# The last stage of a two-layer Fourier kernel in another order: filters of eight images, the first scalar chain ahead of the last filter, and sums moved between engines

## The chip, the cores and the metric

The kernel runs on the eight cores of one Trainium2 chip. Each core has a matrix engine (TensorE, PE in the rows), a vector engine (VectorE, DVE), an engine for functions of one variable (ScalarE, ACT), GpSimd (POOL) and a queue of transfers issued by SyncE (SP). They run their own instruction lists and wait for each other by semaphores. Each core works on one of the eight samples of the batch and none talks to another. The metric is the device time in microseconds of the slowest core.

## The reference

Two layers, each adding to its input a convolution of its group-normed self. The first is a full spectral convolution over 32 channels. The second is a small attention block, whose end is the part that matters here:

```python
def _inorm(x, w=None, b=None):           # per image of 128 x 128
    mu = jnp.mean(x, axis=(-2, -1), keepdims=True)
    var = jnp.var(x, axis=(-2, -1), keepdims=True)
    y = (x - mu) * jax.lax.rsqrt(var + EPS)
    ...
def _fno_layer(x, conv_w, skip_w, oh, ow, inner_norm=False, act=False):
    skip = jnp.einsum('bixy,oi->boxy', x, skip_w)
    ...
    xf = _spectral_conv(x, conv_w, oh, ow)   # rfft2, low modes times weights, irfft2
    if inner_norm:
        xf = _inorm(xf)
    y = xf + skip
    if act:
        y = jax.nn.gelu(y, approximate=False)
    return y
...
a = _inorm(p + xa, attn_w, attn_b)
an = _inorm(a, norm2_w, norm2_b)
m = _fno_layer(an, m0cw, m0sw, H, W, inner_norm=True, act=True)
m = _fno_layer(m, m1cw, m1sw, H, W, inner_norm=True, act=False)
out = _inorm(m, mon_w, mon_b) + a
```

One sample is 32 channels, so one core has 32 images of 128 x 128 here, with a spectrum of 128 x 33 kept modes each.

## The kernel before

All is float32 and written out by hand: each engine has its list, and semaphores (`wait_ge`, `then_inc`) order them. No planner is involved. The 32 images go in eight quads of four (`m` is 0 to 7).

The last stage, from about 376 us on, does the two last `_fno_layer`s and the last norm. Its loop has steps `s`, in which every engine does the piece of another quad:

- TensorE turns the spectrum of quad `s` back, rows first (L1203) and, after ScalarE's copy of that half result (L1496), columns (L1207). VectorE adds the skip (L1822), ScalarE takes the Gelu (L1500), TensorE begins the forward transform of the result (L1398), and ScalarE or VectorE copies those waves (L1195).
- When the waves of a part (`PARTS`, of eight images, the last two of four) are there, TensorE ends the transform (L300 to L303), ScalarE copies one half of the spectrum (`VU3`, L1513) and VectorE multiplies it with the weights m1 (`filtered`, L1715 to L1719). `conv1` (`D3`) is then the filtered spectrum.
- ScalarE also squares the images for their variance (L1508, one per image, with the accumulated sum read out behind each) and the filtered spectra for their energies (`square_filtered`, L1489). VectorE sums those squares (`energies`, L1735) and the products of filtered and unfiltered spectra (`shared`, L1725, L1730).
- VectorE computes `residual(m)` (L1705), which is `p + xa` scaled and added to the layer's input, for each quad.

The two norms of the last layer are not computed on images. Mean, variance, energy and covariance of an image follow from sums: TensorE adds each over the 128 partitions (`image_sums`, L1366 to L1370, and `spectral_sums`, L1376 and L1378), and VectorE makes one scale for the convolution, one for the skip and one constant per image of them, in some twenty operations on 128 x 16 values: `before_root`, `between_roots` and `behind_roots`. ScalarE's square root (`root_of`, L1484) stands between them twice. This chain runs twice, for `GROUPS` of 16 images each: I call them the first and the second chain.

Behind a chain `last_spectrum` (L1811 to L1815) puts the scaled spectrum together in pieces of four or eight images, and TensorE turns each quad back again: `last_rows` (L1203), ScalarE's `last_half` (L1532), `last_columns` (L1425). ScalarE scales the images for the skip (`skip`, L1525). In `finish` VectorE adds that to the residual (L1874; GpSimd does so for the last three quads, L1250) and adds the columns (L1880), and SyncE stores the quad. `keep_clock(bank, n)` multiplies a constant with 512 columns of constants `n` times, into a bank that nobody reads (L308).

## Time and profile before

| | us |
|---|---|
| median of the runs before | 454.11 |
| three runs | 453.26, 454.17, 454.11 |
| the profiled execution | 453.26 |
| its span on core 2, the slowest | 451.1 |
| spans of all cores | 435.9 to 451.1 |

| engine, core 2 | busy us | share of the span |
|---|---|---|
| TensorE | 332.7 | 74% |
| VectorE | 306.1 | 68% |
| ScalarE | 160.5 | 36% |
| GpSimd | 74.3 | 16% |

The profile is of one execution, and times in it count from the span's start. Shares are means over stages that differ: transfers keep the first 220 us busy, and in the last 75 us, of which the change is part, they stand almost still until the stores. What counts there is which engine waits for which. In a time line, `[1.46 <-ACT bulk L1513]` behind a row says that the engine was idle for 1.46 us ahead of it, and what ended that. `x4` says that four such instructions were merged. PEclk is the clock that TensorE was granted, 1.00 being 2.4 GHz and 0.50 the lower level of 1.2 GHz.

### The profile page before, as it was taken

The numbers are of one execution on the slowest core, as the hardware profiler recorded it, in microseconds if no ns is written. First come the engines' busy times: TensorE is split into PE (matmuls) and PEld (weight loads), VectorE is DVE, ScalarE is ACT, GpSimd is POOL, SyncE is SP. The second block draws the span as 40 slices with busy tenths as digits, with TensorE's granted clock in tenths as the row PEclk, the third lists the DMA queues.
The fourth block names the chain that finished last, engine by engine and source line by source line (L and its number), as shares of the span: only waits on it lengthen the run. The fifth ranks groups of instructions, "written<-read, shape, count | busy, mean of one in ns | idle before, by whom it ended". The sixth has DMA issues, their size and how long they took to land. (4 is left out here: it accounts for less than half of the span.)

```text
span 451.1 us, 11061 instructions; the slowest of 8 cores (435.9 to 451.1 us)
## 1 busy us (share of the span) xinstructions
PE 332.7 (74%) x4674; PEld 209.0 (46%) x4674; DVE 306.1 (68%) x658; ACT 160.5 (36%) x484; POOL 74.3 (16%) x43
## 2 busy tenths in 40 slices
PE   0589574555554567879595998989999969997576
PEld 0564232223232234445263874444565655776443
DVE  2669678436699886576637759952264677877987
ACT  3663111101111112122037326653463322666454
POOL 1000000000000039980094000005600000200004
PEclk9999889979999999898987788855688875899599
DMA  8999999999999999999800310731127000000004
GB/s 233 340 347 332 342 342 342 318 337 339 339 344 339 341 340 334 336 328 344 286 8 0 110 32 3 168 70 48 49 76 199 13 1 0 1 1 1 0 9 180
DMA packets 22273, 85.43 MB, mean 189 GB/s; under 512 B 1680, under 2 KB 10000, under 8 KB 13904
## 3 DMA queue, kind: packets, MB, share of 16 engines
q1 hardware_dynamic: 21136, 80.18, 53.5%
q10 hardware_dynamic: 1088, 4.54, 3.3%
q8 instruction: 37, 0.61, 0.6%
q14 instruction: 12, 0.10, 0.1%
HBM read 78.43 MB, written 6.29 MB: 188 GB/s over the span
## 5 line engine op out<-in xcount | busy, mean ns | idle before, releaser
L485 PE MATMUL banks<-bulk 128*32 128x256 f32 x1040 | 76.0, 411 | 68.2 <-issue 35.7
L292 POOL TENSOR_TENSOR bulk<-coef,cst 128x1024 f32<-128x1024 f32 x33 | 64.7, 2003 | 257.2 <-DVE coef L725 164.0
L556 ACT COPY bulk<-banks 64x128 f32<-64x128 f32 x130 | 35.3, 271 | 149.0 <-PE banks L466 148.2
L619 DVE TENSOR_TENSOR twin<-banks,cst 128x512 f32<-128x512 f32 x65 | 44.9, 690 | 57.0 <-PE banks L485 56.3
L485 PEld LDWEIGHTS banks<-bulk 128*32 128x32 f32 x1040 | 32.4, 114 | 95.1 <-issue 45.1
L622 DVE TENSOR_REDUCE mixed<-twin 128x64 f32<-128x512 f32 x65 | 67.5, 1038 | 2.2
L466 PE MATMUL banks<-cst,bulk 128*64 128x128 f32 x520 | 45.6, 297 | 2.8 <-issue 1.8
L466 PEld LDWEIGHTS banks<-cst,bulk 128*64 128x64 f32 x520 | 29.2, 143 | 31.5 <-issue 27.1
L821 PE MATMUL banks<-bulk 32*32 32x256 f32 x1056 | 36.6, 501 | 6.2 <-issue 4.4
L828 ACT COPY bulk<-banks 128x512 f32<-128x512 f32 x46 | 25.8, 588 | 29.0 <-PE banks L821 28.9
L828 DVE COPY bulk<-banks 128x512 f32<-128x512 f32 x20 | 13.8, 691 | 19.2 <-PE banks L821 19.2
L1203 PE MATMUL banks<-cst,bulk 128*64 128x128 f32 x256 | 22.9, 335 | 4.1 <-DVE bulk L1815 3.2
L1203 PEld LDWEIGHTS banks<-cst,bulk 128*64 128x64 f32 x256 | 19.6, 216 | 12.0 <-issue 7.6
L821 PEld LDWEIGHTS banks<-bulk 32*32 32x32 f32 x1056 | 14.2, 141 | 20.9 <-issue 15.3
L1264 PE MATMUL banks<-bulk,probs 128*32 128x128 f32 x512 | 20.9, 332 | 0.0
L800 DVE TENSOR_TENSOR bulk<-bulk,g_both 128x1024 f32<-128x1024 f32 x18 | 20.6, 1220 | 0.1
L1264 PEld LDWEIGHTS banks<-bulk,probs 128*32 128x32 f32 x512 | 17.8, 135 | 3.6 <-issue 2.3
L394 PE MATMUL banks<-cst,mixed 128*32 128x128 f32 x512 | 16.1, 281 | 0.3 <-DVE xs L737 0.3
L394 PEld LDWEIGHTS banks<-cst,mixed 128*32 128x32 f32 x512 | 14.1, 112 | 3.5 <-issue 2.0
L1250 POOL TENSOR_TENSOR xs<-xs,bulk 128x512 f32<-128x512 f32 x3 | 5.1, 1713 | 52.0 <-DVE bulk L1815 52.0
L456 PE MATMUL banks<-cst,bulk 128*128 128x130 f32 x64 | 10.2, 337 | 2.7 <-DVE bulk L610 2.7
L886 PE MATMUL banks<-bulk 128*32 128x256 f32 x144 | 11.7, 441 | 0.0
(335 smaller groups left out, 505.0 us busy)
## 6 DMA issues: line engine op xcount, KB each, us to landing
bulk<-in_w SPq DMA_DIRECT2D x64, 1024.0 KB, 14.4
xs<-in_x SPq DMA_DIRECT2D x4, 512.0 KB, 9.0
g_d<-mixed ACTq DMA_DIRECT2D x4, 512.0 KB, 4.0
mixed<-g_d SPq DMA_DIRECT2D x4, 512.0 KB, 8.9
mix_d<-twin SPq DMA_DIRECT2D x8, 256.0 KB, 2.3
mixed<-mix_d SPq DMA_DIRECT2D x4, 512.0 KB, 7.4
out<-bulk SPq DMA_DIRECT2D x8, 256.0 KB, 2.3
bulk<-in_weights ACTq DMA_DIRECT2D x1, 1120.0 KB, 13.0
```

The costliest lines, as they stand in the source:

```text
L292: return nc.gpsimd.tensor_tensor(table_of(f).rearrange("p (m k) -> p m k", k=KQ), coef[:, f * 2 * NH:(f + 1) * 2 * NH].unsqueeze(2).broadc ...
L394: last = nc.tensor.matmul(image(bank, k)[at:at + 32, :], dv[:, b, NIM * (2 * p + e) + k, first:first + 32], rhs[:, c * N:(c + 1) * N], sta ...
L466: last = nc.tensor.matmul(spec_bank(j)[64 * f:64 * f + 64, 0:2 * PAIRS], waves[:, at:at + 2 * T], K("along_y")[:, (2 * f + e) * P:(2 * f + ...
L485: last = nc.tensor.matmul(bank[32 * q:32 * q + 32, b * KY * T:(b + 1) * KY * T], operands[:, at:at + 4 * KY], weights_of(j)[:, k * KY * T: ...
L556: last = nc.scalar.copy(x_tiles[rows, j % XTILES, :, f, :], spec_bank(j)[rows, 0:2 * PAIRS].rearrange("p (m a) -> p m a", a=2))
L619: tt(t.rearrange("p (s k o) -> p s k o", s=SETS, k=KY), ps[4 + j % 4].rearrange("p (s k o) -> p s k o", s=SETS, k=KY), K("own_ky").unsquee ...
L622: nc.vector.tensor_reduce(dv[:, :, :, j], t.rearrange("p (s k o) -> p s o k", s=SETS, k=KY), AX.X, ALU.add).then_inc(d_ready, 1)
L800: return tensor_tensor(prod[n % PBUFS].rearrange("p (n s) -> p n s", s=T), src[:, j, :].unsqueeze(1).broadcast_to([P, NH, T]), by_head.uns ...
L821: last = nc.tensor.matmul(ps[2 * unit(f, half) + k][32 * q:32 * q + 32, 0:256], XU3[32 * r:32 * r + 32, f, :], table_of(f)[32 * r:32 * r + ...
L828: copy(slot(f).rearrange("p (n r c) -> p r n c", n=8, r=Q)[:, 2 * half:2 * half + 2], ps2[unit(f, half)].rearrange("p (r x) -> p r x", r=2 ...
L1203: last = nc.tensor.matmul(image(ps[m % 2], k)[64 * c:64 * c + 64, :], s, K(name), start=True, stop=True, tile_position=(0, 64 * c))
L1264: last = nc.tensor.matmul(ps[6][32 * i:32 * i + 32, 0:P], probs[:, n * T:(n + 1) * T], slot(f)[:, n * P:(n + 1) * P], start=(n == 0), stop ...
```

## The change

It works in the last stage alone, and adds one small constant.

- The last two filters, of four images each, become one of eight (`PARTS`).
- VectorE does the first chain (`before_root`, `between_roots`) without the third part's sums in it, then the last filter, then `behind_roots`; those sums follow later, between pieces of `last_spectrum`.
- ScalarE squares the images of the last two quads later: two images of quad 6 behind the third part's copy, the other six behind the first chain's second root. A square root of a small constant loads the root's table earlier. ScalarE also takes over the square of the symmetrised column (`square_herm`) and the energies of the last part, with the accumulated sum (`energies_of_last`).
- VectorE's `herm_energy` shrinks to one operation, and the chains lose two: the variance is scaled in the addition that follows, and the covariance is read from its bank in the multiplication that uses it (with the new constant `w_twice`).
- Residuals move forward, so that none is left in the second chain; two additions of `finish` (`add_skip`) stand there instead.
- TensorE gets a `keep_clock` behind the last transform, and in the last rows and columns the second chain's sums follow rows 2 instead of columns 0, and columns 3 stand ahead of rows 4.
- ScalarE copies the halves (`last_half`) ahead of the scalings (`skip`) for the first three quads.

```diff
-        PARTS = (0, 8, 16, 24, 28, T)
+        PARTS = (0, 8, 16, 24, T)
...
-        after_at = {4 + 2 * c + 1: c for c in range(3)}
-        after_at[QUADS + 2] = NPARTS - 2
+        after_at = {4 + 2 * c + 1: c for c in range(FIRST_PARTS)}
+        RESIDUALS = ((), (), (1,), (2,), (3, 4), (5,), (6,), (7,))
+        square_no = lambda c: c + 1 + (c >= FIRST_PARTS) + (c == NPARTS - 1)
...
+                pe.wait_ge(v_ready, QUADS - 1)
+                keep_clock(ps[2], CLOCK4)
                 image_sums(1)
                 last_rows(0)
                 last_rows(1)
                 last_columns(0)
+                last_rows(2)
                 spectral_sums(1)
-                for m in range(2, QUADS):
+                last_columns(1)
+                last_rows(3)
+                last_columns(2)
+                last_columns(3)
+                last_rows(4)
+                for m in range(5, QUADS):
                     last_rows(m)
                     last_columns(m - 1)
...
+                def energies_of_last():
+                    for i in range(PARTS[NPARTS - 1], T):
+                        last = nc.scalar.activation(A3[:, 1:MF, i], D3[:, 1:MF, i], ACT.Square, accum_out=e_rows[:, i:i + 1])
+                    last.then_inc(conv1_sq, 1)
+
+                def square_herm(g):
+                    act.wait_ge(herm4_ps, g + 1)
+                    nc.scalar.activation(herm_sq[:, GROUPS[g]], energy_bank[g][:, 0:GROUPS[g].stop - GROUPS[g].start], ACT.Square).then_inc(conv1_sq, 1)
...
                 for s in range(QUADS + 3):
+                    if s == QUADS:
+                        square_herm(0)
...
+                    if s == QUADS + 1:
+                        nc.scalar.activation(tiny[:, :], stat[:, 0:1], ACT.Sqrt, scale=0.0)
+                        square_filtered(2)
+                        root_of(0, 0)
                     if s in part_at:
...
+                    if s == QUADS:
+                        square_images(QUADS - 2, 0, 2)
+                root_of(0, 1)
+                square_images(QUADS - 2, 2, NIM)
+                square_images(QUADS - 1, 0, NIM)
+                square_herm(1)
+                energies_of_last()
...
                 act.wait_ge(scales, 2)
+                last_half(0)
                 skip(0)
-                last_half(0)
+                last_half(1)
                 skip(1)
-                last_half(1)
+                last_half(2)
                 root_of(1, 0)
+                last_half(3)
                 skip(2)
-                last_half(2)
                 root_of(1, 1)
-                last_half(3)
                 skip(3)
...
                     if s == QUADS + 1:
                         before_root(0)
-                        shared(after_at[s])
-                        between_roots(0, [lambda: energies(after_at[s])])
-                    elif s == QUADS + 2:
-                        behind_roots(0)
-                        dve.wait_ge(scales, 2)
-                        dve.wait_ge(o_mul, 1)
-                        last_spectrum(0, 0)
-                        shared(after_at[s])
-                        energies(after_at[s])
-                        last_spectrum(0, 1)
+                        between_roots(0)
...
+                behind_roots(0)
+                dve.wait_ge(scales, 2)
+                dve.wait_ge(o_mul, 1)
+                last_spectrum(0, 0)
+                last_spectrum(0, 1)
+                shared(2)
+                energies(2)
+                last_spectrum(0, 2)
+                shared(3)
+                herm_energy(1)
                 shared_rows(1)
...
                 before_root(1)
-                residual(QUADS - 2)
+                add_skip(0)
                 between_roots(1)
-                residual(QUADS - 1)
+                add_skip(1)
                 behind_roots(1)
```

Three places, as the programs have them. Lines of the changed program are counted in it, some two to thirty later than before.

TensorE, from the last part's transform (L300 to L303) to the second chain's sums, before:

```order
L303 MATMUL banks<-bulk,cst 128x132
L1366 MATMUL banks<-bulk,cst 128x16
L1368 MATMUL banks<-m_sq,cst 128x16
L1370 MATMUL banks<-bulk,cst 128x16
L1203 MATMUL banks<-cst,bulk 64x128 x16
L1425 MATMUL banks<-bulk,cst 128x512
L1376 MATMUL banks<-e_rows,cst 128x16
L1378 MATMUL banks<-cov_rows,cst 128x16
L1203 MATMUL banks<-cst,bulk 64x128 x8
L1425 MATMUL banks<-bulk,cst 128x512
```

and now:

```order
L303 MATMUL banks<-bulk,cst 128x264
L308 MATMUL banks<-cst 128x512 x2
L1368 MATMUL banks<-bulk,cst 128x16
L1370 MATMUL banks<-m_sq,cst 128x16
L1372 MATMUL banks<-bulk,cst 128x16
L1205 MATMUL banks<-cst,bulk 64x128 x16
L1427 MATMUL banks<-bulk,cst 128x512
L1205 MATMUL banks<-cst,bulk 64x128 x8
L1378 MATMUL banks<-e_rows,cst 128x16
L1380 MATMUL banks<-cov_rows,cst 128x16
L1427 MATMUL banks<-bulk,cst 128x512
L1205 MATMUL banks<-cst,bulk 64x128 x8
```

Two products of constants stand behind the transform, and rows 2 (x8) ahead of the second chain's sums.

ScalarE, from the waves of quad 6 (L1195) to the first chain's roots (L1484), before:

```order
L1195 COPY bulk<-banks 128x3x132
L1508 ACTIVATE twin,m_sq<-bulk 128x128 x4
L1513 COPY bulk<-banks 128x33x8
L1195 COPY bulk<-banks 128x3x132
L1508 ACTIVATE twin,m_sq<-bulk 128x128 x4
L1513 COPY bulk<-banks 128x33x4
L1489 ACTIVATE bulk<-bulk 128x33x8
L1484 ACT_TABLE_LOAD
L1484 ACTIVATE bulk<-bulk 128x16
L1513 COPY bulk<-banks 128x33x4
L1484 ACTIVATE bulk<-bulk 128x16
```

and now:

```order
L1197 COPY bulk<-banks 128x3x132
L1543 COPY bulk<-banks 128x33x8
L1513 ACTIVATE twin,m_sq<-bulk 128x128 x2
L1197 COPY bulk<-banks 128x3x132
L1537 ACT_TABLE_LOAD
L1537 ACTIVATE tiny<-stat 128x1
L1499 ACTIVATE bulk<-bulk 128x33x8
L1494 ACTIVATE bulk<-bulk 128x16
L1543 COPY bulk<-banks 128x33x8
L1494 ACTIVATE bulk<-bulk 128x16
L1513 ACTIVATE twin,m_sq<-bulk 128x128 x6
L1508 ACTIVATE herm_sq<-banks 128x16
```

The copy of the third part (33x8) now follows the waves directly, six squares of images (`m_sq`) come behind both roots, and the table is loaded ahead of the third part's square.

VectorE, behind the first piece of the scaled spectrum (its last row, 1x4, is L1815), before:

```order
L1815 TENSOR_TENSOR bulk<-bulk 1x4
L1725 TENSOR_TENSOR bulk<-bulk 128x33x4
L1730 TENSOR_REDUCE cov_rows<-bulk 128x4
L1735 TENSOR_REDUCE e_rows<-bulk 128x4
L1811 TENSOR_TENSOR bulk<-bulk 128x33x4
L1814 TENSOR_TENSOR bulk<-bulk 128x33x4
L1815 TENSOR_TENSOR bulk<-bulk 1x4
L1857 TENSOR_TENSOR bulk<-bulk 128x33x4
L1744 COPY herm_sq<-banks 128x16
L1745 SCALAR_TENSOR_TENSOR herm_sq<-herm_sq,cst 128x16
L1735 TENSOR_REDUCE e_rows<-bulk 128x4
L1748 TENSOR_TENSOR e_rows<-e_rows,herm_sq 128x16
```

and now:

```order
L1841 TENSOR_TENSOR bulk<-bulk 1x4
L1837 TENSOR_TENSOR bulk<-bulk 128x33x4
L1840 TENSOR_TENSOR bulk<-bulk 128x33x4
L1841 TENSOR_TENSOR bulk<-bulk 1x4
L1757 TENSOR_TENSOR bulk<-bulk 128x33x8
L1762 TENSOR_REDUCE cov_rows<-bulk 128x8
L1767 TENSOR_REDUCE e_rows<-bulk 128x8
L1837 TENSOR_TENSOR bulk<-bulk 128x33x8
L1840 TENSOR_TENSOR bulk<-bulk 128x33x8
L1841 TENSOR_TENSOR bulk<-bulk 1x8
L1757 TENSOR_TENSOR bulk<-bulk 128x33x8
L1762 TENSOR_REDUCE cov_rows<-bulk 128x8
```

The sums of the third part (33x8) have come here, the last part's energies have gone, and all pieces of the first half of the spectrum are ready ahead of the last part's sums.

## Rows read from the trace of the kernel before

**Rows 1.** Head of the page.

```profile
span 451.1 us, 11061 instructions; the slowest of 8 cores (435.9 to 451.1 us)
```

**Rows 2.** Chain that ended last, 424 to 438: start, us, what.

```profile
424.22 3.71 PE banks L1203 x32
...
429.94 0.23 DVE bulk L1766
...
437.51 1.26 PE banks L1203 x16
```

**Rows 3.** Time line of VectorE, first chain: start, us, work, idle before.

```profile
413.88 0.43 DVE L1717 TENSOR_TENSOR bulk<-bulk,small 128x264 f32<-128x264 f32 x1 [1.46 <-ACT bulk L1513]
...
416.14 0.17 DVE L1762 COPY bulk<-banks 128x16 f32<-128x16 f32 x1
...
418.08 0.43 DVE L1725 TENSOR_TENSOR bulk<-bulk 128x264 f32<-128x264 f32 x1
...
419.65 0.17 DVE L1778 TENSOR_TENSOR bulk<-bulk 128x16 f32<-128x16 f32 x1
...
421.46 0.29 DVE L1715 TENSOR_TENSOR bulk<-banks,small 128x132 f32<-128x132 f32 x1
...
422.21 0.17 DVE L1778 TENSOR_TENSOR bulk<-bulk 128x16 f32<-128x16 f32 x1
...
424.02 0.15 DVE L1815 TENSOR_TENSOR bulk<-bulk 1x4 f32<-1x4 f32 x1
...
427.67 0.43 DVE L1811 TENSOR_TENSOR bulk<-bulk 128x264 f32<-128x264 f32 x1
```

**Rows 4.** Time line of ScalarE, 411 to 418.

```profile
411.40 0.63 ACT L1500 ACTIVATE bulk<-bulk 128x512 f32<-128x512 f32 x1 [2.05 <-DVE bulk L1822]
411.94 0.47 ACT L1195 COPY bulk<-banks 128x396 f32<-128x396 f32 x1
412.31 0.31 ACT L1508 ACTIVATE twin<-bulk 128x128 f32<-128x128 f32 x1
...
413.49 0.36 ACT L1513 COPY bulk<-banks 128x264 f32<-128x264 f32 x1
...
415.91 1.28 ACT L1484 ACT_TABLE_LOAD   x1
417.40 0.22 ACT L1484 ACTIVATE bulk<-bulk 128x16 f32<-128x16 f32 x1 [0.21 <-DVE bulk L1768]
```

**Rows 5.** Time line of TensorE, 422 to 448.

```profile
422.34 0.61 PE L1366 MATMUL banks<-bulk,cst 128*128 128x16 f32 x2 [5.39 <-DVE bulk L1719]
...
437.51 1.26 PE L1203 MATMUL banks<-cst,bulk 128*64 128x128 f32 x16 [2.93 <-DVE bulk L1815]
...
445.43 1.98 PE L1425 MATMUL banks<-bulk,cst 128*128 128x512 f32 x4
```

**Rows 6.** Granted clock (PEclk) in two stretches of 2 us.

```profile
420.00:422.00 2.00, 0.00 (x0) 0.00 (x0) 1.72 (x10) 0.42 (x2) 0.00 (x0) 0.50 0.00 0
...
436.00:438.00 2.00, 0.49 (x7) 0.52 (x9) 1.85 (x8) 1.28 (x4) 0.00 (x0) 1.00 0.00 0
```

**Rows 7.** Time line of VectorE, second chain and end.

```profile
431.48 1.14 DVE L1705 SCALAR_TENSOR_TENSOR xs<-mixed,bulk,xs 128x128 f32<-128x128 f32 x4
...
437.21 0.15 DVE L1815 TENSOR_TENSOR bulk<-bulk 1x4 f32<-1x4 f32 x1
...
444.72 1.06 DVE L1874 TENSOR_TENSOR xs<-xs,bulk 128x512 f32<-128x512 f32 x1
```

**Rows 8.** Time line of VectorE before the chains.

```profile
388.34 1.12 DVE L1822 SCALAR_TENSOR_TENSOR bulk<-mixed,bulk,banks 128x128 f32<-128x128 f32 x4 [1.06 <-PE banks L1207]
...
395.19 0.43 DVE L1715 TENSOR_TENSOR bulk<-banks,small 128x264 f32<-128x264 f32 x1 [0.53 <-PE banks L303]
```

**Rows 9.** Time line of GpSimd in the last stretch.

```profile
441.85 5.06 POOL L1250 TENSOR_TENSOR xs<-xs,bulk 128x512 f32<-128x512 f32 x3 [51.98 <-DVE bulk L1815]
```

**Rows 10.** Time line of TensorE on core 7.

```profile
433.73 2.08 PE L1425 MATMUL banks<-bulk,cst 128*128 128x512 f32 x2
```

More of the change, by code:

```diff
@@ L1489, in square_filtered, with square_images @@
                     nc.scalar.activation(A3[:, :, t8], D3[:, :, t8], ACT.Square).then_inc(conv1_sq, 1)
+                def energies_of_last():
[5 more added lines that the diff above has]
+                    nc.scalar.activation(herm_sq[:, GROUPS[g]], energy_bank[g][:, 0:GROUPS[g].stop - GROUPS[g].start], ACT.Square).then_inc(conv1_sq, 1)
+                def square_images(m, lo, hi):
+                    act.wait_ge(m_ready, m + 1)
+                    for i in range(NIM * m + lo, NIM * m + hi):
+                        last = nc.scalar.activation(image(twin, i % (2 * NIM)), image(m_img, i), ACT.Square, accum_out=m_sq[:, i:i + 1])
+                    if hi == NIM:
+                        last.then_inc(m_squared, 1)
                 for s in range(QUADS + 3):
+                    if s == QUADS:
+                        square_herm(0)
                     if s < QUADS:
@@ L1505, in _ @@
                             copy_waves4(m, nc.scalar.copy).then_inc(rf4_act, 1)
-                        act.wait_ge(m_ready, m + 1)
-                        for i in range(NIM * m, NIM * m + NIM):
-                            last = nc.scalar.activation(image(twin, i % (2 * NIM)), image(m_img, i), ACT.Square, accum_out=m_sq[:, i:i + 1])
-                        last.then_inc(m_squared, 1)
+                        if m < QUADS - 2:
+                            square_images(m, 0, NIM)
+                    if s == QUADS + 1:
+                        nc.scalar.activation(tiny[:, :], stat[:, 0:1], ACT.Sqrt, scale=0.0)
+                        square_filtered(2)
+                        root_of(0, 0)
                     if s in part_at:
@@ L1827, in _ @@
                         late_constants()
-                    if 3 <= s < 3 + QUADS - 3:
-                        residual(s - 2)
+                    for m in RESIDUALS[s] if s < QUADS else ():
+                        residual(m)
                     if 2 <= s < QUADS + 2:
@@ L1869, in finish @@
                 def finish(m):
-                    if m < POOL_FROM:
-                        dve.wait_ge(skip_ready, m + 1)
-                        dve.wait_ge(pre_ready, m + 1)
-                        link(tt(quad(xs, m), quad(xs, m), quad(m_img, m), ALU.add))
-                    else:
+                    if 2 <= m < POOL_FROM:
+                        add_skip(m)
+                    elif m >= POOL_FROM:
                         dve.wait_ge(with_skip_ready, m - POOL_FROM + 1)
```

42 lines of the change are left out of this document (15 added, 27 removed).

## The prediction

> **What bounds the kernel now.** I read the head of the page first: core 2 is the slowest, with 451.1 us [rows 1]. The profiled execution took 453.26 us, so 2.16 lie outside the span; the median of the three runs shown is 454.11, 0.85 above this one. Next I read the chain that ended last, and then the time lines of the engines over its last 40 us, where the diff works. There the chain runs through TensorE's inverse rows (L1203), VectorE's second chain (from L1766) and TensorE again from 437.51 to the end [rows 2]. So the end is set by when VectorE hands over its two scalar chains, and by what TensorE does behind each.
>
> The first chain: VectorE waits 1.46 us for ScalarE's copy of the third part's spectrum, starts the chain (L1762) at 416.14, puts 1.57 us of other sums into it (418.08 to 419.65) and releases the first inverse rows at 424.17, the end of L1815 [rows 3]. The copy that it waited for stands on ScalarE behind four squares of 412.31 to 413.49, and the square root behind a table load at 415.91 [rows 4]. TensorE meanwhile stands idle for 5.39 us [rows 5], and the granted clock is 0.50 afterwards, the lower level of 1.2 GHz [rows 6]. So its first 32 row matmuls take 3.71 us, against 1.26 for 16 at the full clock [rows 2, 5].
>
> The second chain starts at 429.94, when TensorE gets to its sums, and releases rows at 437.36: 7.42 us, with two residuals of four images in it, 1.14 each [rows 2, 7]. From 437.51 TensorE works without a gap to 447.41 [rows 5], and the span ends 3.7 us later.
>
> **The change, part by part.** *Residuals.* Two of them (images 24 to 31) move ahead of the chains. VectorE idles 1.06 us at 388.34, and 0.53 at 395.19 with another short wait for ScalarE behind it [rows 8]. One moved residual (about 1.07) fills the first gap, the other the second pair of waits. I take 0; without that cover it is 1.1 us each. Their places in the second chain go to two additions that stood in `finish`.
>
> *First chain.* ScalarE's squares of quad 6 now come behind the copy, so the copy starts at 412.31 and not at 413.49: 1.18 us earlier [rows 4]. VectorE's multiplication moves from 413.88 to 412.7, the filter ends at 413.6, which is also when TensorE's first sums are in, and the chain starts there instead of at 416.14. Its own first half took 1.26 up to the root (416.14 to 417.40 [rows 3, 4]), less one operation 1.1, to 414.7. ScalarE: two squares (0.6) to 413.2, a copy (0.37, as from 411.94 to 412.31) to 413.6, the table load (1.28) to 414.9, a one-column root (0.2), the square of the third part (0.4), and the root (0.22) ends at 415.6 [rows 4]. So the moved table load bounds this place by 0.4 us. Then what ran from 419.65 to 421.46 (1.81) ends at 417.45. The last filter, now eight images wide, takes 1.2 (three operations of 0.43, overlapping, as L1717 has it) where four images took 0.75 (421.46 to 422.21), to 418.6. The rest of the chain took 1.97 (422.21 to 424.17) [rows 3] and so ends at 420.6. First term: 424.17 - 420.6 = 3.6 us.
>
> *Between the chains.* VectorE now does the next piece of the spectrum (three operations on four images, 0.75 as from 421.46 to 422.21), the third part's product and two reductions that stood inside the first chain (1.57), the piece of eight images (1.0: two of 0.43, as L1811 at 427.67, and a short one), the last part's product and one reduction (1.0, two thirds of 1.57), two fused sums (0.3) and three short steps (0.2 each): 420.5 + 5.25 = 425.75 [rows 3]. ScalarE has taken over eight energies of 128x32 with accumulation, which the trace does not show: from below 0.22 each (128x16, no accumulation), from above 0.295 (a quarter of 412.31 to 413.49, 128x128 with accumulation) [rows 4], so 1.8 to 2.4 us. From 419.4 they end by 421.8 at the latest; the first to want ScalarE is the copy behind the first rows, at 421.9. I take 2.0 us of work and no cost; the upper end leaves 0.1. Six squares of images also stand later now, behind the second root (1.8 us from 417.4), and two waits hang on them: TensorE's sum of the squares comes at 419.2 and is done by 419.9, ahead of rows 0; ScalarE's square of the symmetric column waits for TensorE's product of the last filter (418.7), with the energies and the copy of rows 0 queued behind it, and starts at 419.2.
>
> TensorE: rows 0 and 1, columns 0 and rows 2 at the full clock take 1.25, 1.25, 1.0 and 1.25 (1.26 for the rows, 1.98 for two columns [rows 5]), the last not before its piece of the spectrum at 423.9: to 425.3, and then the second sums, 425.65. That meets VectorE's 425.75. Before, this point was 429.94: 4.2 us gained, 0.6 of it here.
>
> *Second chain.* Two additions of 0.7 replace two residuals of 1.07 (minus 0.7), two small operations go (minus 0.4), and a wait for the covariance: 7.42 becomes 6.2, rows from 431.95 instead of 437.36. ScalarE's second root is queued behind the copy of rows 3 and the scalings of quad 2; that ends it at about 429.9, just as VectorE has done its addition. Gained so far 5.4.
>
> *Behind it.* Columns 3 now stand ahead of rows 4, in TensorE's wait: one column group of 1.0 less (half of 1.98 [rows 5]) in the tail of 9.9. VectorE's own tail (three additions, eight sums) ends within 0.1 us of that.
>
> *Clock.* All of this is at the full clock, which rests on two extra 512-column products from 415.95 to 418.0 (twice 0.99; at the half clock up to 4.0, and then rows 0 are up to 1.0 us late: bounds 0 to 1.0, I take 0). Behind them TensorE waits 0.6 us, forms three sums, and gets rows at 420.65. Before, nothing stood in that gap.
>
> The sum: 3.6 + 0.6 + 1.2 + 1.0 = 6.4 us; 453.26 - 6.4 = 446.9. If the runs keep their distance to the profiled execution it is 447.7; I take 447.3, between the two.
>
> **A rule weighed.** In the tail GpSimd adds three quads (5.06 us, 1.69 each [rows 9]), and VectorE's additions beside it take 1.06 instead of 0.69 [rows 7]. Now GpSimd starts with VectorE's third addition, so two of VectorE's three lie beside it, as before: no new term. The Trainium skill, SBUF — State Buffer, section "Who interferes with whom", says that a VectorE instruction with two SBUF inputs and a GpSimd one that reads SBUF hold the shared port exclusively, the loser waiting for the whole instruction. The 0.37 us lost per addition here is less than such a wait; what the rule would make of the tail is rival B.
>
> **The rivals.** *A, the clock falls all the same.* TensorE is busy for about 1.0 of the 2.6 us between 418.0 and 420.65. For it: the fall at an idle engine [rows 5, 6]. Against it: through the 2.93 us idle ahead of 437.51 core 2 kept 1.00 [rows 6]. Then rows 0 to 2 and columns 0 take 1.85 and 2.0 each (half of 3.71; core 7 shows 2.08 [rows 10]): second sums at 428.5 instead of 425.7, and 2.8 us of the gain are gone: 450.1.
>
> *B, VectorE and GpSimd block each other in the tail.* If each addition waits for a whole one of the other, VectorE's third, fourth and fifth additions and GpSimd's three take turns: 3 x 0.7 + 5.06 + 2 waits behind sums of 0.6, then the last sums; some 1.1 us later than TensorE's end: 448.4. Against it: 1.06, not 2.4, in the trace. By the skill's rule it would be this case.
>
> *C, the clock falls in the wait ahead of rows 4.* Core 7 shows that at the same place: its columns there take 2.08 [rows 10]. The wait is now 2.0 and not 2.9 us, and the price two row groups and one column group at half clock, 1.7: 449.0.
>
> *D, slower than before: the clock falls at 418 and does not come back.* Eight row groups of 1.85 and eight column groups of 2.0 without a wait, 30.8 from 420.6, end TensorE at 451.4 against 447.41: 4.0 us slower, 457.3. It decides when four of the eight pairs (1.6 each) run at the half clock on the path. Against it: the clock was back at 1.00 in the row of 436 [rows 6], and work is denser now.
>
> *E, no change:* the chains are earlier, but the tail waits for something else, such as ScalarE's scalings, queued in another order now. ScalarE's load per quad there, 1.8, stays under TensorE's 2.2, so little speaks for it: 453.5.
>
> **How the numbers follow.** Forecast 0.66; A 0.12, B 0.07, C 0.08; D 0.04; E 0.03. The predicted time is the forecast's, 447.3. Its own range is 446.0 to 448.8: the unknown costs (1.0 and 0.1) above, the profiled run's distance to the median below and above. To leave out no more than 2 in 10 with room for B, C and A, the range is 445.8 to 450.6. A measurement of this kernel tells about 0.2% from no change. Faster by more than that: forecast, A, B and C, 0.93; within it, E, 0.03; slower, D, 0.04.
>
> **What would show it.** Right: the third part's copy straight behind that of quad 6's waves; first rows 9.2 us behind the start of the last Gelu (411.4 to 420.6) instead of 12.8; 16 rows in 1.26 there, clock 1.00 throughout; second chain 6.2 us long; columns 3 ahead of rows 4; 8.9 us from rows 4 to the last columns. Wrong: rows 0 and 1 taking 3.7 (A), additions near 2 us in the tail (B), columns near 2.0 behind rows 4 (C), VectorE waiting for ScalarE's energies or for the second root.

## The result, and the profile after

| | before | changed |
|---|---|---|
| median of 12 runs, us | 453.27 | 449.02 |
| lowest to highest, us | 448.6 to 456.71 | 445.11 to 451.31 |
| the profiled execution, us | 453.26 | 445.11 |

The ratio of the times is 0.9893, with a 95% interval of 0.9846 to 0.994: 4.9 us faster (2.7 to 7.0). The ratio is of the fast executions alone (no half of the chip over 1% longer at a lower clock, and within 1.5% of the fastest) and the medians are of all twelve; of the profiles below only e3's is of a slow execution, and its undisturbed cores 0 to 3 give the same points as all eight. The forecast was 447.3, 1.7 us below the measured median, and its gain was 6.4. The median lies outside the forecast's own range (446.0 to 448.8) and inside the wider one (445.8 to 450.6), which made room for rivals A, B and C.

Whole times of this kernel scatter by more than the terms of the sum: the two profiled executions differ by 8.2 us. The stages ahead of the last one scatter too: the last Gelu begins between 395.4 and 411.4 us on the eight cores of before, and between 390.1 and 407.2 in the changed kernel. So I compare the last stage by itself, in us behind the start of the last Gelu of each core, as the medians of the eight cores:

| behind the last Gelu | before | changed | gain | forecast |
|---|---|---|---|---|
| first rows released | 12.77 | 9.51 | 3.3 | 9.2 |
| second chain begins (energies read) | 18.47 | 15.34 | 3.1 | 14.35 |
| second chain releases rows | 25.75 | 21.62 | 4.1 | 20.55 |
| end of the last columns | 36.56 | 31.48 | 5.1 | 29.6 |
| end of the span | 40.30 | 34.87 | 5.4 | 33.3 |

The forecast's column is the prediction's own points less 411.40 (420.6, 425.75, 431.95, and 447.41 and 451.1 each less 6.4). So 5.4 us came of 6.4, inside the interval of the whole times, and against the forecast's points 0.3 is missing at the first rows, 0.7 more at the second chain's start, 0.1 in that chain, and 0.8 behind it, 1.9 in all. Those points count from core 2 of before, whose last columns end 0.55 us ahead of the median of its eight cores; by the gains, 1.3 is missing there.

The head of the page after:

```profile
span 443.0 us, 11050 instructions; the slowest of 8 cores (424.7 to 443.0 us)
```

ScalarE's time line on core 4, which is now the slowest:

```profile
407.23 0.63 ACT L1528 ACTIVATE bulk<-bulk 128x512 f32<-128x512 f32 x1 [1.97 <-DVE bulk L1848]
407.76 0.47 ACT L1197 COPY bulk<-banks 128x396 f32<-128x396 f32 x1
408.13 0.38 ACT L1543 COPY bulk<-banks 128x264 f32<-128x264 f32 x1
...
409.58 1.28 ACT L1537 ACT_TABLE_LOAD   x1
...
411.30 0.20 ACT L1494 ACTIVATE bulk<-bulk 128x16 f32<-128x16 f32 x1
...
417.09 0.19 ACT L1503 ACTIVATION_READ_ACCUMULATOR bulk<-bulk 128x1 f32 x1
418.75 0.59 ACT L1564 COPY bulk<-banks 128x512 f32<-128x512 f32 x1 [1.47 <-PE banks L1205]
```

The third part's copy stands straight behind the waves, 0.90 us behind the Gelu where it was 2.09 [rows 4]. The root is at 4.07 instead of 6.00. The energies end at 417.28 (417.09 and 0.19), and then ScalarE is idle for 1.47 us until the first rows.

VectorE on the same core:

```profile
409.37 0.17 DVE L1790 COPY bulk<-banks 128x16 f32<-128x16 f32 x1
...
411.60 0.18 DVE L1802 TENSOR_TENSOR bulk<-bulk 128x16 f32<-128x16 f32 x1 [0.68 <-ACT bulk L1494]
...
416.44 0.15 DVE L1841 TENSOR_TENSOR bulk<-bulk 1x4 f32<-1x4 f32 x1
...
422.90 0.17 DVE L1794 TENSOR_SCALAR bulk<-banks 128x16 f32<-128x16 f32 x1 [1.23 <-PE banks L1378]
...
429.02 0.15 DVE L1841 TENSOR_TENSOR bulk<-bulk 1x4 f32<-1x4 f32 x1
...
433.35 1.22 DVE L1887 TENSOR_TENSOR xs<-xs,bulk 128x512 f32<-128x512 f32 x1
434.60 0.69 DVE L1904 TENSOR_TENSOR bulk<-banks,xs 128x512 f32<-128x512 f32 x1
435.21 1.10 DVE L1887 TENSOR_TENSOR xs<-xs,bulk 128x512 f32<-128x512 f32 x1
...
439.65 0.69 DVE L1904 TENSOR_TENSOR bulk<-banks,xs 128x512 f32<-128x512 f32 x1 [0.17 <-PE banks L1427]
```

The first chain begins (409.37) as soon as its filter is done. It has one wait, 0.68 for the root. Against [rows 3] the first rows are released at 416.59, 9.36 behind the Gelu. The second chain waits 1.23 us for TensorE's sums and then takes 6.27, to 429.17. Between the same two points it took 7.28 before (the table's 18.47 and 25.75); the 7.42 of [rows 2, 7] counts from the row ahead of that read.

TensorE on the same core:

```profile
411.50 1.88 PE L308 MATMUL banks<-cst 128*128 128x512 f32 x4
414.77 0.40 PE L1368 MATMUL banks<-bulk,cst 128*128 128x16 f32 x2 [1.39 <-DVE bulk L1751]
...
416.65 3.57 PE L1205 MATMUL banks<-cst,bulk 128*64 128x128 f32 x32 [0.70 <-DVE bulk L1841]
...
429.31 3.30 PE L1205 MATMUL banks<-cst,bulk 128*64 128x128 f32 x32 [2.21 <-DVE bulk L1841]
432.54 1.64 PE L1427 MATMUL banks<-bulk,cst 128*128 128x512 f32 x2
...
437.57 1.98 PE L1427 MATMUL banks<-bulk,cst 128*128 128x512 f32 x4
```

And its windows there: stretch, length, busy time of TensorE, of its weight loads, of VectorE, ScalarE and GpSimd, then the granted clock (PEclk), the share of the DMA engines and GB/s:

```profile
414.00:416.00 2.00, 1.11 (x6) 0.89 (x6) 1.82 (x9) 1.97 (x17) 0.00 (x0) 1.00 0.00 0
416.00:418.00 2.00, 1.35 (x12) 1.35 (x14) 1.84 (x8) 1.28 (x12) 0.00 (x0) 0.64 0.00 0
418.00:420.00 2.00, 2.00 (x23) 1.95 (x20) 1.90 (x6) 1.25 (x4) 0.00 (x0) 0.51 0.00 0
...
430.00:432.00 2.00, 2.00 (x24) 1.81 (x23) 1.89 (x6) 1.15 (x4) 0.00 (x0) 0.55 0.41 146
432.00:434.00 2.00, 2.00 (x8) 0.71 (x4) 1.97 (x4) 1.96 (x7) 1.26 (x1) 0.60 0.33 121
```

Here is what the forecast had not taken. The idle time ahead of the sums is 1.39 instead of 5.39 [rows 5] and the clock is still 1.00 there. Then it falls to the lower level for rows 0 and 1, and once more for rows 4 and 5. The other cores show that this is not the same everywhere. Cores 0 to 3 were granted 0.81 in this stretch, as core 0's window shows:

```profile
412.00:414.00 2.00, 1.40 (x4) 0.32 (x2) 1.83 (x8) 1.66 (x12) 0.00 (x0) 0.81 0.00 0
```

Their added products took 2.27 us instead of 1.88 and left only 0.60 of idle time ahead of the sums, and their first rows came 0.3 later (9.66 behind the Gelu). These four did not fall to the lower level ahead of rows 0; they did ahead of rows 4 (3.34 to 3.60 for rows 4 and 5). Core 0:

```profile
413.91 0.44 PE L1368 MATMUL banks<-bulk,cst 128*128 128x16 f32 x2 [0.60 <-DVE bulk L1751]
...
415.78 2.27 PE L1205 MATMUL banks<-cst,bulk 128*64 128x128 f32 x32 [0.62 <-DVE bulk L1841]
```

Core 6 is the other way round, with columns 0 at 2.08 and rows 4 and 5 at 2.60:

```profile
399.50 2.80 PE L1205 MATMUL banks<-cst,bulk 128*64 128x128 f32 x32 [0.71 <-DVE bulk L1841]
402.23 2.08 PE L1427 MATMUL banks<-bulk,cst 128*128 128x512 f32 x2
...
412.35 2.60 PE L1205 MATMUL banks<-cst,bulk 128*64 128x128 f32 x32 [2.21 <-DVE bulk L1841]
```

Cores 0 to 3 lost the clock in the second gap, 6 and 7 in the first, 4 and 5 in both. None kept it through both.

### The profile page after: what moved, and what is told of

Read it like the earlier page. It is cut to its first block and busy times, and to the rows that moved or that the text cites. A ratio compares the mean times of both kernels' runs of the same rounds, so it can differ in the third digit from the quotient of the medians.

```text
span 443.0 us, 11050 instructions; the slowest of 8 cores (424.7 to 443.0 us)
## 1 busy us (share of the span) xinstructions
PE 330.9 (75%) x4670; PEld 206.9 (47%) x4670; DVE 304.7 (69%) x644; ACT 161.8 (37%) x500; POOL 73.8 (17%) x43
## 5 line engine op out<-in xcount | busy, mean ns | idle before, releaser
L485 PE MATMUL banks<-bulk 128*32 128x256 f32 x1040 | 76.2, 412 | 66.5 <-issue 36.1
L822 PE MATMUL banks<-bulk 32*32 32x256 f32 x1056 | 35.2, 474 | 5.1 <-issue 3.3
L444 PE MATMUL banks<-stat,cst 128*128 128x2 f32 x8 | 2.2, 349 | 13.6 <-DVE stat L605 13.6
L1252 POOL TENSOR_TENSOR xs<-xs,bulk 128x512 f32<-128x512 f32 x3 | 3.8, 1277 | 49.3 <-ACT bulk L1557 49.3
## 6 DMA issues: line engine op xcount, KB each, us to landing
xs<-in_x SPq DMA_DIRECT2D x4, 512.0 KB, 10.1
```

The costliest lines, as they stand in the source:

```text
L485: last = nc.tensor.matmul(bank[32 * q:32 * q + 32, b * KY * T:(b + 1) * KY * T], operands[:, at:at + 4 * KY], weights_of(j)[:, k * KY * T: ...
L822: last = nc.tensor.matmul(ps[2 * unit(f, half) + k][32 * q:32 * q + 32, 0:256], XU3[32 * r:32 * r + 32, f, :], table_of(f)[32 * r:32 * r + ...
```

## The experiments

The theory: what is missing against the forecast is mostly TensorE's clock, lost in one of two gaps, ahead of rows 0 (rival A) or ahead of rows 4 (rival C). Its rival: a queue holds the end, ScalarE's (roots, energies) or the additions on VectorE and GpSimd, and the clock is beside the point. All points below are again medians of eight cores behind the last Gelu:

| kernel | first rows | second chain | its rows | last columns | span end | whole time to before |
|---|---|---|---|---|---|---|
| before | 12.77 | 18.47 | 25.75 | 36.56 | 40.30 | 1 |
| changed | 9.51 | 15.34 | 21.62 | 31.48 | 34.87 | 0.9893 |
| changed again (e9) | 9.37 | 15.91 | 22.18 | 31.38 | 34.73 | 0.9878 [0.9807, 0.995] |
| e1 no products | 9.36 | 16.20 | 22.48 | 33.12 | 36.48 | 0.9909 [0.9851, 0.9966] |
| e2 products alone | 12.76 | 18.79 | 26.09 | 36.20 | 39.84 | 1.0008 [0.9978, 1.0037] |
| e3 products in the second gap too | 9.37 | 15.87 | 22.15 | 31.34 | 34.68 | 0.9883 [0.9766, 1.0001] |
| e4 old order of rows | 9.36 | 14.52 | 22.09 | 34.44 | 37.82 | 0.9851 [0.9758, 0.9944] |
| e5 residuals back | 9.36 | 14.57 | 21.48 | 31.84 | 35.38 | one execution |
| e6 squares early | 11.04 | 17.39 | 23.66 | 33.99 | 37.40 | one execution |
| e7 roots free | 9.36 | 14.50 | 20.77 | 29.95 | 33.28 | 0.9835 [0.9776, 0.9895] |
| e8 best | 9.05 | 14.17 | 20.44 | 29.64 | 33.06 | 0.9877 [0.9825, 0.9929] |
| e10 best, no products | 9.06 | 14.70 | 20.97 | 30.16 | 33.52 | 0.9856 [0.9786, 0.9927] |

The intervals of the whole times are 0.6 to 2.4% wide. They tell all versions that have the new chain from before but e3, whose interval reaches 1.0001, and none of those from another. The conclusions below rest on the stage's points, of one profiled execution of each kernel.

**e1, without the added products.**

```diff
-                pe.wait_ge(v_ready, QUADS - 1)
-                keep_clock(ps[2], CLOCK4)
                 image_sums(1)
```

> The changed kernel without the two added products of constants behind the last transform. Measured by the time from the start of the last Gelu to the end of the last columns on TensorE (median of eight cores: 36.6 us before, 31.5 with the change). Theory (the gain is the earlier chains, the clock is an aid): rows 0 and 1 take 3.7 us on all cores, the second sums come 1 to 2 us later, and the stretch is 32.5 to 33.5. Rival (the kept clock is the main part of the gain): 34.5 or more.

TensorE on core 4:

```profile
410.06 0.61 PE L1368 MATMUL banks<-bulk,cst 128*128 128x16 f32 x2 [3.10 <-DVE bulk L1749]
...
411.94 3.69 PE L1205 MATMUL banks<-cst,bulk 128*64 128x128 f32 x32 [0.28 <-DVE bulk L1839]
```

Behind 3.10 us of idle time even the sums are at the lower level (0.61 against 0.40), and rows 0 and 1 take 3.36 to 3.71 on all cores. The last columns come 1.6 us later, and seven cores lose the clock ahead of rows 4 as well. So the products are worth 1.6 us in the changed order, though they don't keep the clock throughout.

**e2, the products alone, in the kernel before.**

```diff
+                pe.wait_ge(v_ready, QUADS - 1)
+                keep_clock(ps[2], CLOCK4)
                 image_sums(1)
```

> The kernel before, with nothing but the two products of constants behind its last transform. Theory: VectorE has its own part of the second chain ready only 17.9 us behind the last Gelu, so even at the full clock the second chain starts there at the earliest instead of at 18.2 to 18.8; the stretch to the last columns falls by 0.3 to 0.8 us from 36.6. Rival (the clock is the main part): it falls by 3 us or more.

TensorE on core 1:

```profile
415.25 0.61 PE L1366 MATMUL banks<-bulk,cst 128*128 128x16 f32 x2 [3.68 <-DVE bulk L1721]
...
417.13 3.72 PE L1203 MATMUL banks<-cst,bulk 128*64 128x128 f32 x32 [0.31 <-DVE bulk L1817]
```

Behind the products 3.68 us of idle time are left, and the clock falls as before on all eight cores. The first three points agree with before within 0.35, and the whole time doesn't change. The last columns come 0.36 earlier, inside what I expected, but not for the reason that I gave: no core of this run lost the clock ahead of rows 4, where four cores of before did. What the products give in the changed kernel they give only because the earlier chain has shortened the gap.

**e3, the products in the second gap too.**

```diff
                 last_columns(3)
+                keep_clock(ps[5], 2)
                 last_rows(4)
```

> The changed kernel with two more products of constants between columns 3 and rows 4, where TensorE waits 2.2 us. Theory (the gain fell short of the sum because the clock falls ahead of rows 4 on six of eight cores): rows 4 and 5 take 2.5 us together on all cores instead of 3.3 to 3.6, and the stretch from the last Gelu to the last columns falls from 31.5 to 30.3. Rival (something else slows these rows): no change, or longer by what the products hold up rows 4.

TensorE on core 4:

```profile
429.23 1.88 PE L308 MATMUL banks<-cst 128*128 128x512 f32 x4
431.60 2.60 PE L1205 MATMUL banks<-cst,bulk 128*64 128x128 f32 x32 [0.49 <-DVE bulk L1842]
```

Rows 4 and 5 take 2.58 to 2.62 on all cores, and from the second chain's rows to the last columns it is 9.2 us instead of 9.9. The total still missed: here all eight cores lost the clock in the first gap (rows 0 and 1 from 2.81, columns 0 up to 2.08), so the second chain began 0.5 later. And e9 shows that after such a loss the clock holds in the second gap without help. So e3 says what the tail takes at the full clock, and hardly whether the products hold it.

**e4, the old order of rows and columns.**

```diff
-                last_rows(2)
                 spectral_sums(1)
-                last_columns(1)
-                last_rows(3)
-                last_columns(2)
-                last_columns(3)
-                last_rows(4)
-                for m in range(5, QUADS):
+                for m in range(2, QUADS):
                     last_rows(m)
                     last_columns(m - 1)
```

> The changed kernel with TensorE's last rows and columns in the order of before: second sums behind columns 0, columns 3 behind rows 4. Theory: the second chain starts within 0.5 us of now on cores 0 to 3 and up to 1 earlier on the others, one column group of 1.0 is back in the tail, and the stretch from the last Gelu to the last columns is 32.0 to 32.7 against 31.5. Rival (the order of TensorE carries most of the gain): 34 or more.

VectorE on core 2, behind two of its additions:

```profile
417.95 0.17 DVE L1796 TENSOR_TENSOR bulk<-bulk 128x16 f32<-128x16 f32 x1 [0.50 <-ACT bulk L1488]
...
421.40 0.17 DVE L1796 TENSOR_TENSOR bulk<-bulk 128x16 f32<-128x16 f32 x1 [0.88 <-ACT bulk L1488]
```

and TensorE:

```profile
423.51 2.00 PE L1205 MATMUL banks<-cst,bulk 128*64 128x128 f32 x16 [3.06 <-DVE bulk L1835]
```

The sums come earlier and the chain starts 0.8 us earlier, but it takes 7.57 instead of 6.27: ScalarE's roots stand behind the copies of rows 2 and 3, the second one behind quad 2's scalings too, so VectorE waits 0.50 and 0.88. That is the rival's queue. TensorE then idles 3.06 us, and five cores lose the clock. The last columns come later than I expected, since I had not priced that loss. On the three cores that kept it, 10.1 us lie between the chain's rows and the end of the last columns, against 9.1 on cores 6 and 7 of the changed kernel: columns 3 in the wait are worth 1.0.

**e5, the last two residuals back in the second chain.**

```diff
-        RESIDUALS = ((), (), (1,), (2,), (3, 4), (5,), (6,), (7,))
+        RESIDUALS = ((), (), (), (1,), (2,), (3,), (4,), (5,))
...
-                add_skip(0)
+                residual(QUADS - 2)
...
-                add_skip(1)
+                residual(QUADS - 1)
...
-                    if 2 <= m < POOL_FROM:
+                    if m < POOL_FROM:
```

> The changed kernel with the residuals where they were: two of them in the second chain, and the additions of the first two quads back behind it. Theory: the second chain, from its energy to the first rows behind it, is 0.75 us longer (7.0 instead of 6.3), and with the two additions back in VectorE's tail the end of the span lies 0.8 to 1.9 us further behind the last Gelu than the 34.9 of the changed kernel. Rival (the chain waits for its second root on ScalarE anyway): no change in either.

VectorE on core 2, from the chain's start to its end:

```profile
415.77 0.17 DVE L1794 TENSOR_SCALAR bulk<-banks 128x16 f32<-128x16 f32 x1
...
416.75 1.14 DVE L1737 SCALAR_TENSOR_TENSOR xs<-mixed,bulk,xs 128x128 f32<-128x128 f32 x4
...
422.53 0.15 DVE L1841 TENSOR_TENSOR bulk<-bulk 1x4 f32<-1x4 f32 x1
```

The chain takes 6.91 instead of 6.27, and the points ahead of it show no cost of residuals in their new places: the first rows are as early. Seven cores kept the clock ahead of rows 0 here (2.23 to 2.30) and lost it ahead of rows 4 (3.63 to 3.91). Core 2:

```profile
410.61 2.30 PE L1205 MATMUL banks<-cst,bulk 128*64 128x128 f32 x32 [0.70 <-DVE bulk L1841]
...
422.83 3.83 PE L1205 MATMUL banks<-cst,bulk 128*64 128x128 f32 x32 [2.83 <-DVE bulk L1841]
```

Their start of the second chain, 14.57, is that of the full clock, and VectorE does not wait ahead of it (415.77). The end of the span lies 0.5 us behind that of the changed kernel; I had expected 0.8 to 1.9.

**e6, the squares of quads 6 and 7 early.**

```diff
-                        if m < QUADS - 2:
-                            square_images(m, 0, NIM)
+                        square_images(m, 0, NIM)
...
-                    if s == QUADS:
-                        square_images(QUADS - 2, 0, 2)
...
-                square_images(QUADS - 2, 2, NIM)
-                square_images(QUADS - 1, 0, NIM)
```

> The changed kernel with ScalarE's squares of the last two quads where they were, ahead of the copy of the third part and of the table load. Theory (ScalarE bounds the first chain up to its first root): the first root starts 5.6 us behind the last Gelu instead of 4.1 to 4.4, and the first rows are released at 10.9 instead of 9.4 to 9.7; the stretch to the last columns grows by about 1.5. Rival (VectorE's order is what brought the first chain forward): at most 0.4 later.

ScalarE on core 7, where the Gelu starts at 403.66:

```profile
405.75 0.36 ACT L1542 COPY bulk<-banks 128x264 f32<-128x264 f32 x1
...
409.40 0.20 ACT L1494 ACTIVATE bulk<-bulk 128x16 f32<-128x16 f32 x1
```

The root starts at 5.74 instead of 4.07, and the first rows come at 11.04 instead of 9.36 (cores 4 to 7 of the changed kernel): 1.7 us later, both. So ScalarE's order is about half of the first chain's 3.3 us. The rest is of the size of the third part's sums that left the chain (1.57 us, 418.08 to 419.65 in [rows 3]), but no run puts these back alone. The last columns come 2.5 us later and not 1.5 as expected: behind 2.56 us of idle time all eight cores lost the clock ahead of rows 0 (3.31 to 3.69).

**e7, the second chain's sums ahead of rows 2, and ScalarE's second roots ahead of the copies.**

```diff
-                last_rows(2)
                 spectral_sums(1)
+                last_rows(2)
...
-                last_half(2)
                 root_of(1, 0)
-                last_half(3)
-                skip(2)
+                last_half(2)
                 root_of(1, 1)
+                last_half(3)
+                skip(2)
                 skip(3)
```

> The changed kernel with the second chain's sums ahead of rows 2, as in the order of before, and with both roots of that chain ahead of ScalarE's copies of rows 2 and 3. Theory (in the run with the old order of rows the chain started at 14.5 us behind the last Gelu, 0.8 earlier, but lost 1.3 to its roots, which stood behind those copies): the chain starts at 14.5, the rows behind it at 20.7 instead of 21.6, and the last columns end at 29.9 with the clock kept, 30.9 without, against 31.5. Rival (the chain is VectorE's own work and the roots are in time): rows behind it no earlier than 21.5.

TensorE on core 6:

```profile
424.86 2.60 PE L1205 MATMUL banks<-cst,bulk 128*64 128x128 f32 x32 [0.91 <-DVE bulk L1841]
```

The points came as expected. The chain starts as early as in e4 and takes 6.27 with the roots out of the queue. The gap ahead of rows 4 is 0.88 to 1.04 instead of 2.21, and no core lost the clock in it. The first gap still lost it on all cores (rows 0 and 1 from 2.86 to 3.36), but the sums no longer stand behind rows 2 and the end doesn't move.

**e8, that and the first root ahead of the third part's square, with three products.**

```diff
                         nc.scalar.activation(tiny[:, :], stat[:, 0:1], ACT.Sqrt, scale=0.0)
-                        square_filtered(2)
                         root_of(0, 0)
+                        square_filtered(2)
...
-                keep_clock(ps[2], CLOCK4)
+                keep_clock(ps[2], 3)
```

> The same, and the first chain's root ahead of the square of the third part on ScalarE, and three products of constants behind the last transform instead of two. Theory: first rows at 9.1 us behind the last Gelu (0.3 earlier), rows 0 and 1 in 2.5 us on all cores, second chain at 14.2, rows behind it at 20.4, last columns at 29.6 if the clock is kept: 1.9 us less than the changed kernel, and some 1.5% less time than the kernel before. Rival: the third product holds up the sums, and nothing is gained over the run without it.

TensorE on core 3:

```profile
409.73 0.40 PE L1368 MATMUL banks<-bulk,cst 128*128 128x16 f32 x2 [0.22 <-DVE bulk L1751]
...
411.60 2.30 PE L1205 MATMUL banks<-cst,bulk 128*64 128x128 f32 x32 [0.70 <-DVE bulk L1841]
```

The points again came as expected: to the end of the span 1.8 us less than the changed kernel and 7.2 less than before. The clock did not: with 0.22 of idle time ahead of the sums five cores kept the clock and three lost it all the same (rows 0 and 1 at 2.88 to 2.96).

**e9, the changed kernel again, on another chip, beside e10.** Its only edit writes the constant `CLOCK4` out as 2.

> The changed kernel itself, beside the run that follows. Theory (the gain is that of the last stage, and the rest of the time varies with the stages ahead of it): first rows at 9.4 us behind the last Gelu, last columns at 31.3 to 33, so 4 to 5.3 us less than the kernel before, 0.9 to 1.2% of its time. Rival (the profiled pair showed 8.2 us, so something outside the last stage gained too): 1.5% or more.

TensorE on core 0:

```profile
410.87 2.87 PE L1205 MATMUL banks<-cst,bulk 128*64 128x128 f32 x32 [0.71 <-DVE bulk L1841]
...
423.84 2.58 PE L1205 MATMUL banks<-cst,bulk 128*64 128x128 f32 x32 [2.21 <-DVE bulk L1841]
```

All eight cores lose the clock ahead of rows 0 (2.80 to 3.04, columns 0 up to 2.08) and keep it ahead of rows 4 (2.58 to 2.60). The second chain starts 0.6 later than in the first profile and the tail is 0.7 shorter: the last columns end at 31.38 and 31.48. So where the clock goes differs between two executions of one program, here on two chips, while the end of the last columns stayed within 0.1. The whole time (1.2% less, 0.5 to 1.9) agrees with the theory and does not exclude the rival's 1.5%.

**e10, e8 without any products.**

```diff
-                pe.wait_ge(v_ready, QUADS - 1)
-                keep_clock(ps[2], 3)
                 image_sums(1)
```

> The kernel with the sums ahead of rows 2, the roots ahead of the copies and the first root ahead of the square, and no added products of constants. Theory (the products keep the clock for rows 0 and 1, and that reaches the end through the second sums): rows 0 and 1 take 3.7 us, the second chain starts at 15.0 to 15.6 us behind the last Gelu instead of 14.2, and the last columns end at 30.4 to 31 instead of 29.6. Rival (TensorE is not on the path there): within 0.2 of the run with three products.

TensorE on core 2:

```profile
413.76 3.69 PE L1205 MATMUL banks<-cst,bulk 128*64 128x128 f32 x32 [0.28 <-DVE bulk L1839]
...
425.68 2.60 PE L1205 MATMUL banks<-cst,bulk 128*64 128x128 f32 x32 [0.92 <-DVE bulk L1839]
```

The clock falls ahead of rows 0 as in e1, but the end is only 0.5 later than in e8, less than I expected; in the changed order the two products are worth 1.6. With the sums ahead of rows 2, VectorE waits little for slow rows, and the short gap ahead of rows 4 keeps the clock.

## Why the prediction was right or wrong

The sign and the way of the gain were right. The time lies in the stated range by the room given to the rivals and not by the forecast's own bounds: one step, the clock at no cost, failed, and that is most of what is missing. That 449.02 is nearly the 449.0 of rival C is luck. A and C both came, each on a part of the cores, and at other prices than forecast.

- **First chain, 3.6 forecast, 3.3 measured** (3.1 to 3.6 by core). The copy moved as predicted, and e6 shows that ScalarE's order bounds this place. VectorE waited 0.68 for the root and not 0.4, and cores 0 to 3, at a granted clock of 0.81, released rows 0.3 later than the others.
- **Residuals and energies at no cost: right.** ScalarE does the eight energies in 2.0 us and is idle behind them. e5 shows 0.6 gained in the second chain and nothing lost ahead of it.
- **Between the chains, 0.6 forecast, about 0 left** (gains of 3.3 and 3.1 at its two ends). The prediction had VectorE and TensorE's sums meet. On core 4 VectorE was there, and waited 1.23 us for sums that stood behind slow rows. In e5, at the full clock, the start is 14.57 without a wait: that is 0.2 behind the forecast's 14.35, as are the first rows (9.36 and 9.2), so the rest is the clock. (The prediction adds its 5.25 to 420.5 where its first chain ended at 420.6; the slip is 0.1.)
- **Second chain, 6.2 forecast, 6.27 measured.** Its gain is 1.0 and not 1.2, as between the same points it took 7.28 before. The second root came just in time, as predicted; e4 shows how little was spare there.
- **Columns 3 out of the tail, 1.0 forecast, 1.0 by e4: right.**
- **The clock, "bounds 0 to 1.0, I take 0", is the step that failed.** Its bounds priced only slower products; the fall itself was left to rivals A and C, with 0.12 and 0.08. Both came, each on some of the cores: in the changed kernel's two profiles and in e5, each of the 24 cores lost the clock in at least one of the two gaps. The price follows from the points with a full clock: 14.57 (e5), 6.27 for the chain and 9.2 for the tail (e3, e9) end the last columns at 30.04, against 31.48. So 1.4 of the 1.9 us missing at that point is the clock; the other 0.4 is the first rows (0.2), the second chain (0.1) and the tail (0.1). No run of this order kept the clock through both gaps, so 30.04 is put together from several.
- **The prices of A and C were too high, and their chances too low.** Each loss cost 1.1 to 1.3 us: cores 4 and 5 start the second chain at 15.67 and 15.78, and the tail takes 10.3 to 10.4 on cores 0 to 5. The prediction had 2.8 for A and 1.7 for C (by its own terms, twice 0.6 and 1.0, C would be 2.2); the clock was back by the end of the two row groups or in the columns behind them. It also put the wait behind the products at 0.6, where cores 4 to 7 had 1.39; but e8, with 0.22 there, lost the clock on three cores all the same.
- **The argument against A**, that core 2 had kept 1.00 through 2.93 us idle [rows 5, 6], was one core. Core 7 of the same execution had lost it at that place [rows 10], and so had cores 1, 3 and 6, with columns at 1.91, 2.08 and 1.89. Core 1 of before:

```profile
433.36 1.91 PE L1425 MATMUL banks<-bulk,cst 128*128 128x512 f32 x2
```
- **Rival B did not decide.** VectorE's additions beside GpSimd did get slower (1.22 and 1.10), but the sum of the last columns (439.65) waits for TensorE. It was close: the sum ahead of it had waited for GpSimd and ended at 439.48, 0.17 earlier. GpSimd on core 4:

```profile
432.74 1.28 POOL L1252 TENSOR_TENSOR xs<-xs,bulk 128x512 f32<-128x512 f32 x1 [47.29 <-ACT bulk L1557]
434.49 1.28 POOL L1252 TENSOR_TENSOR xs<-xs,bulk 128x512 f32<-128x512 f32 x1 [0.47 <-ACT bulk L1557]
```

  The addition of 433.35 starts when GpSimd's has 0.67 us to go and takes 0.53 longer than 0.69; that of 435.21 starts with 0.56 to go and takes 0.41 longer. The sum of 434.60, which reads one operand from a bank, keeps 0.69. The Trainium skill, SBUF — State Buffer, section "Who interferes with whom", says that a VectorE instruction with two SBUF inputs contends with a GpSimd one that reads SBUF, under an exclusive lock, and that one with at most one SBUF input, outside the 2-port modes, does not. The trace agrees: the two additions lose about what is left of GpSimd's instruction, less some 0.14, and the sum loses nothing. The 0.37 that the prediction weighed against the rule was such a remainder: on core 2 of before, the addition of 443.03 starts with 0.50 us of GpSimd's first one left (441.85 and 1.68) and loses 0.36.
- **D and E did not come** on any core of the changed kernel. One core (core 3) of e5 came near D: rows and columns near 2.0 from rows 5 to rows 6, and an end at 36.17.

The rival theory of the experiments, a queue, was wrong as the cause of what is missing in VectorE's and ScalarE's lists, but the clock does not cost by itself either. In e7 all cores lost it ahead of rows 0 and the last columns still ended at 29.95, ahead of the 30.04 above: a loss there costs where the second sums stand behind the slow rows. e4 shows that ScalarE's queue is next in line as soon as the sums come earlier, and e7 what both moves give together, 1.5 us; the roots alone were not moved in any run.

## What to carry to other kernels

Price a clock level as a chance, and read the same place on all cores before taking its price as zero: here the forecast went by the one core that had kept it, and four of eight had lost it. Do not price two gaps as if they were independent: the cores that came late out of the loss in the first gap were those that kept the clock in the second. Products that keep the clock are worth little by themselves: they pay where the gap behind them is short, and an order in which nobody waits for the slow work (sums ahead of the rows, roots ahead of the copies) was worth more: without any products the last columns end 3.0 us earlier in that order (e10 against e1; 0.3 of it is the first root ahead of the square). To weigh steps of 1 us in a program whose whole time scatters by 1%, measure from an event at the stage's start on each core.

## What the runs showed of the hardware

- A gap of 2.2 us ahead of rows 4 cost the clock on six of eight cores in one execution of a program, and on none in another (changed and e9).
- What happened in that gap went with how the loss ahead of rows 0 had ended. Columns 0 take 1.12 us at the full clock and 2.08 at the lower level. In the four runs with a gap of 2.2 us and no products in it (changed, e9, e1, e6), the 13 cores whose columns 0 took 1.73 or more all kept the clock in the gap (rows 4 and 5 in 2.58 to 2.60), and the 19 whose columns 0 took 1.63 or less all lost it (3.19 to 3.60). By this, the added products of e3 held it on cores 0 and 7 (1.12 and 1.61, then 2.62 for rows 4 and 5). Why it is so no run shows, and behind the 3.06 us of e4 it does not hold: four cores with 2.05 to 2.08 lost it there.
- The gap ahead of rows 0, with 1.39 us of idle time and three short sums in it, cost the clock on 36 of 44 cores: four of the changed kernel, all of e3, e7 and e9, seven of e4, but one of e5. With 0.22 us ahead of those sums (e8) it was three of eight.
- Gaps of 0.86 to 1.06 us ahead of rows 4 cost it on none of the 24 cores of e7, e8 and e10.
- On cores 0 to 3 of the changed kernel's profile the granted clock was 0.81 in the stretch up to the first rows, neither of the two levels (1.00 and 0.50): four instructions of 128x512 took 2.27 us there and 1.88 on cores 4 to 7 at 1.00.
- A square of 128x32 with an accumulated sum takes 0.24 us from start to start on ScalarE, against 0.29 for 128x128: the size hardly counts. The Trainium skill, ScalarE: Activation LUTs, section "What ACT_TABLE_LOAD costs", has 186 ns and 0.833 ns per element for an instruction with immediate scale and bias, an estimate of 0.21 for 32 elements; the trace's 0.24 to 0.25 is a little above. The Trainium skill, same page and section, has 1283 ns for a table load; the trace agrees with 1.28 at 409.58.
